# Four small edits behind the attention of a four-layer convolution kernel: picks by a replacing instruction, two statistics, gate columns, and the order of the stores

## The chip, the cores and the metric

The kernel runs on one core of one Trainium2 chip, as one launch. The metric is the device time of that launch in microseconds, the median of three runs. The core's engines are TensorE (matmuls, with their weight loads), VectorE, ScalarE, GpSimd and SyncE, which issues the DMAs. They run their own instruction streams and meet through semaphores.

## The reference

Four layers are applied one after the other to x of shape (2, 256, 64, 64), float32. The arithmetic below is cut to what the change touches.

```python
# layer 0: group norm, attention over 4096 positions in 4 heads, projection, residual
# layer 1: batch norm, depthwise 3x3 + pointwise convolution, linear attention, then
o = dw_sep_conv(o, out_dw, out_pw)
out = o + x
res = out
out = relu(batchnorm(out, bn2_g, bn2_b))        # statistics over both images
x = einsum('bchw,oc->bohw', out, mlp_w) + res
# layer 2: a gate per position
q = einsum('ec,bcn->ben', Wq, xf) + bq;  k = einsum('ec,bcn->ben', Wk, xf) + bk
s = relu(einsum('e,ben->bn', wq_c, q) + einsum('e,ben->bn', wk_c, k))
# ... x + Wexp (s * sum of v) / n + bexp
# layer 3: groups of 8 channels picked by correlation
x_n = x_flat / max(norm(x_flat), 1e-12)
cos = einsum('bcn,bdn->cd', x_n, x_n) / B
_, idx = top_k(-abs(cos).T, 8)                  # per channel
gs = s + s[:, idx[:, 1:]].sum(-1)               # the channel and its picks 1 to 7
gsq = sq + sq[:, idx[:, 1:]].sum(-1)
# mean, var from gs, gsq over 8*H*W; x_hat = (x - mean) * rsqrt(var + eps), gamma, beta
```

## The kernel before, in words

The image stays on the chip as X, 128 partitions by image b, channel tile k or m (two of 128 channels each) and 4096 positions. A block is 512 positions (TB); there are eight a image (NTB). PSUM is used as eight banks of 128 x 512.

Layer 0 fills most of the time and is not touched. In layer 1 `convolve(n)` on TensorE runs a depthwise convolution (L1694), ScalarE and VectorE take its banks into the tile Z (L732, L1128), and `pointwise(b)` multiplies Z by the pointwise weights, block by block, two output tiles m a block and banks of two blocks in turn (L1781). It waits for a block's adds only two blocks later. On VectorE `add_attention(b)` adds each product to X (L1261) and, one block behind, takes the statistics of the block before (`block_stats`, L1255), for both tiles; the last block's follow after the loop. After image 1, `batch_stats` aggregates them (L1094), ScalarE takes the root (L715), and four VectorE operations make scale and shift (L1098 to L1101).

Then `layer2_weights` runs on both engines. On TensorE, once the weights are there, it makes the columns Wq^T wq_c and Wk^T wk_c in a bank not used by the pointwise product (L1800, L1801) and signals l2_a. VectorE copies the columns, spreads them over 128 columns (u_all, L1291), spreads two biases (L1292, L1293) and signals l2_b. These spread tiles lie in the first block of Z, which the pointwise product has read by then. TensorE multiplies them (L1805 to L1808), signals l2_a a second time, and VectorE makes three constants (L1295 to L1298) and signals l2_b a second time. Only then TensorE enters the mlp (L1819), whose inputs ScalarE makes as relu of the scaled X (L785), two tiles a block.

Layers 2 and 3 follow: gates, Gram matrix of transposed blocks (L1858), then cos (256 x 256, as two tiles of 128 x 256), made negative in absolute value. On VectorE, `max` finds the eight largest per row (L1382), `max_index` their places (L1385), a copy makes them floats (L1387). For each of the picks 1 to 7 and each of the tiles, a comparison of a counting row with the pick's place is added up in `pick` (L1392 for the first, L1394 for the other six), each round linked to the next by a semaphore. TensorE turns `pick` (L1886) and sums the groups' statistics with it (L1891).

At the end, ScalarE scales and shifts tile 0 (L819) and VectorE tile 1 (L1425), each in four halves of an image, in place in X; `store_out` on SyncE waits for each half and stores it (L513), eight transfers of 1 MB, image by image, tile 0 before tile 1.

Each engine runs its instructions in the order in which they are written; `link1` makes VectorE wait for its own last result.

Of the kernel before, what the change touches and what calls it, by code (L numbers as in the profile page):

```python
# [12 lines left out]
ALU = mybir.AluOpType  # L13
# [6 lines left out]
B, C, IMG = 2, 256, 64  # L20
HW = IMG * IMG
KT = C // P
# [75 lines left out]
E2 = C // 2  # L98

NSEL = C // 32  # L100
EPS_L3 = 1e-5
BIAS_RUN = (RS - 1) * TABLE + RS + (P // RS) * TABLE

# [19 lines left out]
def build(nc, x, w_qkv_t, w_proj_t, vectors, w1_t, w_out_t, mlp_t, k_norm, rel_table, w2_qk, w2_v_t, w2_exp_t, out):  # L123
    ctx = ExitStack()
    with ctx:
# [15 lines left out]
        def col(name, k=0, n=1):  # L141
            return vec[:, VEC[name] + k:VEC[name] + k + n]
# [121 lines left out]
        gram_s = carve(KT * C, "k", "c", k=KT)  # L264
        gram_01 = carve(P)
        cos = carve(KT * C, "k", "c", k=KT)
# [191 lines left out]
        def z_ready(n):  # L458
            return (n + 1) * CHUNKS * 2
# [5 lines left out]
        @block.sync  # L465
        def _(sp):
            for b in range(B):
                for k in range(KT):
                    for piece in range(X_PIECES):
                        cols = slice(piece * HW // X_PIECES, (piece + 1) * HW // X_PIECES)  # L470
                        sp.dma_start(X[:, b, k, cols], x_t[b, :, k, cols]).then_inc(x_loaded[b][k][piece], 16)
                if b == 0:
                    sp.dma_start(vec[:, :], vectors).then_inc(weights_loaded, 16)
                    sp.dma_start(wqkv[:, :, :], w_qkv_t.rearrange("(k p) o -> p k o", p=P)).then_inc(weights_loaded, 16)
                    sp.dma_start(wproj[:, :, :], w_proj_t.rearrange("(k p) o -> p k o", p=P)).then_inc(weights_loaded, 16)

            def load_weights():
                n = 0
                for dst, src in ((w1, w1_t), (w_out, w_out_t)):
                    for half in range(2):  # L480
                        for k in range(KT):
                            sp.wait_ge(exp_done, exps((HEADS - 1) * NTB + n // 2, n % 2 * NPAIR))
                            n += 1
                            turn = (half * KT + k) * QR
                            sp.dma_start(dst[turn:P, half, k, :], src[k * P:(k + 1) * P - turn, :])\
                                .then_inc(weights1_loaded, 16)
                            if turn:
                                sp.dma_start(dst[0:turn, half, k, :], src[(k + 1) * P - turn:(k + 1) * P, :])\
                                    .then_inc(weights1_loaded, 16)
            def load_late_weights():  # L490
                sp.wait_ge(bias_part, B * KT)
                for dst, src in ((w_mlp, mlp_t), (w2v, w2_v_t)):
                    sp.dma_start(dst[:, :, :], src.rearrange("(k p) o -> p k o", p=P)).then_inc(weights2_loaded, 16)
                sp.dma_start(w2q[:, :, :], w2_qk).then_inc(weights2_loaded, 16)
                sp.dma_start(w2e[:, :], w2_exp_t).then_inc(weights2_loaded, 16)

            def load_table():

                sp.dma_start(k_gb[:, :, :], k_norm).then_inc(weights1_loaded, 16)
                for r in range(P // RS):  # L500
                    if r >= TABLE_FIRST:
                        sp.wait_ge(q_ready, (r - TABLE_FIRST) * KT + 1)
                    first = rel_table[:, r * TABLE:r * TABLE + BIAS_RUN]
                    src = bass.AP(first.tensor, first.offset, [[1, RS], [TABLE * TABLE, HEADS1], [1, BIAS_RUN]])
                    sp.dma_start(table[r * RS:(r + 1) * RS, :, 0:BIAS_RUN], src).then_inc(table_loaded, 16)

            def store_out():
                for b in range(B):
                    for k in range(KT):
                        for half in range(2):  # L510
                            cols = slice(half * HW // 2, (half + 1) * HW // 2)
                            sp.wait_ge(out_ready[k], 2 * b + half + 1)
                            sp.dma_start(out_t[b, :, k, cols], X[:, b, k, cols]).then_inc(stored, 16)  # L513
                sp.wait_ge(stored, 16 * B * KT * 2)

            load_weights()
            sp.wait_ge(layer0_done, B)
            load_table()
            load_late_weights()
            store_out()  # L520
# [308 lines left out]
        def _(dve):  # L829
# [246 lines left out]
            def later_layers():  # L1076
                chain1 = [0]

                def link1(ins):

                    chain1[0] += 1
                    ins.then_inc(dve1_chain, 1)
                    dve.wait_ge(dve1_chain, chain1[0])
# [166 lines left out]
                def add_attention(b):  # L1250

                    def block_stats(i):
                        for k in range(KT):
                            dve.wait_ge(x_added, (b * NTB + i) * KT + KT + k + 1)
                            dve.bn_stats(stats1[:, k, b, i, :], X[:, b, k, i * TB:(i + 1) * TB]).then_inc(early_stats, 1)  # L1255

                    for i in range(NTB):
                        for m in range(KT):
                            dve.wait_ge(pw_ready, (b * NTB + i) * KT + m + 1)
                            xx = X[:, b, m, i * TB:(i + 1) * TB]  # L1260
                            dve.tensor_tensor(xx, bank[i % 2 * 2 + m][:, :], xx, ALU.add).then_inc(x_added, 1)  # L1261
                        if i > 0:
                            block_stats(i - 1)
                    block_stats(NTB - 1)

                def layer1():
# [16 lines left out]
                    dve.wait_ge(x_added, B * NTB * KT + KT)  # L1283
                    batch_stats("bn2_g", "bn2_b", 2)

                def layer2_weights():

                    dve.wait_ge(l2_a, 1)
                    link1(dve.tensor_copy(u_col[:, :], bank[6][:, 0:KT]))
                    for k in range(KT):  # L1290
                        dve.tensor_scalar(u_all[:, k, :], ones[:, :], u_col[:, k:k + 1], None, ALU.mult)  # L1291
                    dve.tensor_scalar(b2all[:, 0, :], ones[:, :], col("bq"), None, ALU.mult)  # L1292
                    dve.tensor_scalar(b2all[:, 1, :], ones[:, :], col("bk"), None, ALU.mult).then_inc(l2_b, 1)  # L1293
                    dve.wait_ge(l2_a, 2)
                    link1(dve.tensor_copy(c2[:, 2:3], bank[6][:, 8:9]))  # L1295
                    link1(dve.tensor_tensor(c2[:, 1:2], bank[6][:, 7:8], c2[:, 2:3], ALU.subtract))

                    dve.tensor_scalar(c2[:, 0:1], col("bv"), float(HW), None, ALU.mult).then_inc(l2_b, 1)  # L1298
                    dve.wait_ge(l2_b, 2)
# [42 lines left out]
                def layer3():  # L1342
# [42 lines left out]
                        last = dve.max_index(top_i[:, m, :], top[:, m, :], cos[:, m, :])  # L1385
                    link1(last)
                    link1(dve.tensor_copy(top_f[:, :, :], top_i[:, :, :]))  # L1387
                    for n in range(1, NSEL):
                        for m in range(KT):
                            one = top_f[:, m, n:n + 1]  # L1390
                            if n == 1:
                                last = dve.tensor_scalar(pick[:, m, :], count[:, :], one, None, ALU.is_equal)  # L1392
                            else:
                                last = dve.scalar_tensor_tensor(pick[:, m, :], count[:, :], one, pick[:, m, :],  # L1394
                                                                ALU.is_equal, ALU.add)
                        if n < NSEL - 1:
                            link1(last)
                    last.then_inc(pick_ready, 1)
                    for d in range(KT):
                        dve.wait_ge(pick_turned, d + 1)  # L1400
# [41 lines left out]
        def _(pe):  # L1442
# [233 lines left out]
            def later_layers():  # L1676
# [108 lines left out]
                def layer1():  # L1785
                    pe.wait_ge(border_ready, 4)
                    pe.wait_ge(diag_ready, 2 * KT * 9)
                    for b in range(B):
                        convolve(2 * b)
                        queries(b)  # L1790
                        keys(b)
                        pe.wait_ge(q_kept, (b + 1) * NTB * KT)
                        outputs(b)
                        pe.wait_ge(o_placed, (b + 1) * NTB * KT + KT)
                        convolve(2 * b + 1)
                        pointwise(b)

                def layer2_weights():
                    for k in range(KT):
                        pe.matmul(bank[6][:, k:k + 1], w2q[:, 0, k * P:(k + 1) * P], col("wq_c"), start=True, stop=False)  # L1800
                        last = pe.matmul(bank[6][:, k:k + 1], w2q[:, 1, k * P:(k + 1) * P], col("wk_c"),  # L1801
                                         start=False, stop=True)
                    last.then_inc(l2_a, 1)
                    pe.wait_ge(l2_b, 1)
                    pe.matmul(bank[6][:, 7:8], b2all[:, 0, :], col("wq_c"), start=True, stop=False)  # L1805
                    pe.matmul(bank[6][:, 7:8], b2all[:, 1, :], col("wk_c"), start=False, stop=True)
# [86 lines left out]
                    last.then_inc(group_sums, 1)  # L1893

                layer1()
                pe.wait_ge(weights2_loaded, 16 * 4)
                layer2_weights()
                pe.wait_ge(l2_b, 2)
                for b in range(B):
# [66 lines left out]
```

## Time and profile before

| | before |
|---|---|
| median of 3 runs | 3037.43 us (3037.29 to 3039.19) |
| the profiled execution's own time | 3039.17 us |
| its span, first to last instruction | 3037.4 us |
| TensorE matmul busy | 2912.1 us (96%) |
| VectorE busy | 2204.0 us (73%) |
| ScalarE busy | 1614.7 us (53%) |
| GpSimd busy | 1770.2 us (58%) |
| mean granted TensorE clock | 0.987 |

The granted clock is a share of full speed: 1.00 is 2.4 GHz, 0.50 is 1.2 GHz. Times in the views are microseconds from the start of the span. In the order of time, a piece shows its start, its length, engine, line, what it writes and reads, and in brackets how long the engine had been idle and what released it.

### The profile page before, as it was taken

The page shows a single profiled execution, that of the slowest core. Times are in us where ns is not written, and L with a number is a line of the kernel's source. Part 1 is how long each engine was busy: PE and PEld are TensorE (multiplying, and loading weights), DVE is VectorE, ACT ScalarE, POOL GpSimd, SP SyncE. Part 2 cuts the span into 40 slices and gives each one's busy share as a digit, 9 for nine tenths or more (in the row PEclk, how much of TensorE's full clock was granted, in tenths as well). Part 3 has the DMA queues.
Part 4 walks back from the last instruction along what each step waited for, and adds up shares of the span by engine and source line. Part 5 has one row for each costly group of instructions (what it writes and reads, how often), then busy time and mean ns, then how long its engine had stood idle before and what let it go on. Part 6 is the DMA issues. An engine that isn't in the chain of part 4 may idle for free.

```text
span 3037.4 us, 61696 instructions
## 1 busy us (share of the span) xinstructions
PE 2912.1 (96%) x25918; PEld 1591.2 (52%) x25918; DVE 2204.0 (73%) x2692; ACT 1614.7 (53%) x2746; POOL 1770.2 (58%) x840
## 2 busy tenths in 40 slices
PE   6999999999999999999999999999999989999994
PEld 4555555555555555555555556555555553645454
DVE  5788888868788888588888886888877555334554
ACT  5666666656666666366666665666555513121341
POOL 0777777767777777377777776777777720000000
PEclk9999999999999999999999999999999999999997
DMA  3000000000000000000000000000000011000002
GB/s 125 1 1 1 1 1 1 1 1 2 1 1 1 1 1 1 1 1 1 1 1 1 1 1 1 1 1 1 17 13 1 1 20 25 3 4 10 0 1 111
DMA packets 6627, 27.78 MB, mean 9 GB/s; under 512 B 864, under 2 KB 2272, under 8 KB 4320
## 3 DMA queue, kind: packets, MB, share of 16 engines
q1 hardware_dynamic: 6368, 24.00, 2.5%
q8 instruction: 203, 3.33, 0.5%
q14 instruction: 56, 0.46, 0.1%
HBM read 15.61 MB, written 8.39 MB: 8 GB/s over the span
## 4 chain that ended last, share of the span: by engine, by line
PE 93%; DVE 3%; issue 1%; ACT 1%; POOL 0%; DMA 0%; ACTq 0%; POOLq 0%; DVEq 0%
PE pvo L1590 31%; PE st L1580 29%; PE mx L1560 9%; PE misc L1549 3%; PE mx L1694 3%; PE mx L1858 1%; PE st L1694 1%; PE mx L1819 1%; PE st L1713 1%; PE mx L1713 1%; PE st L1609 1%; DVE arena L942 1%; PE st L1781 1%; PE misc L1600 1%; PE mx L1609 1%
## 5 line engine op out<-in xcount | busy, mean ns | idle before, releaser
L679 ACT ACTIVATE arena<-st 128x512 f32<-128x512 f32 x2048 | 1214.2, 596 | 855.4 <-PE st L1580 836.5
L597 POOL TENSOR_TENSOR arena<-arena 128x1024 f32<-128x1024 f32 x640 | 1512.4, 2363 | 83.6 <-ACT arena L679 38.3
L942 DVE TENSOR_REDUCE arena<-mx 128x1 f32<-128x1024 f32 x1024 | 1200.2, 1214 | 293.1 <-PE mx L1560 281.8
L1590 PE MATMUL pvo<-arena 128*64 128x256 f32 x8192 | 1285.7, 385 | 1.5 <-ACT arena L679 1.4
L1580 PE MATMUL st<-arena 128*64 128x512 bf16 x8192 | 1275.5, 380 | 4.9 <-ACT arena L679 4.2
L1590 PEld LDWEIGHTS pvo<-arena 128*64 128x64 f32 x8192 | 598.3, 136 | 421.5 <-issue 137.1
L1580 PEld LDWEIGHTS st<-arena 128*64 128x64 bf16 x8192 | 508.3, 110 | 357.5 <-issue 34.3
L593 POOL TENSOR_TENSOR arena<-arena 128x1024 f32<-128x1024 f32 x64 | 151.1, 2360 | 584.9 <-ACT arena L679 584.9
L1560 PE MATMUL mx<-arena 64*128 64x512 bf16 x2048 | 312.7, 382 | 12.9 <-DVE arena L942 12.9
L615 POOL IOTA arena<- 128x256 f32 x1 | 0.3, 345 | 364.5 <-DVE X L1261 364.5
L1560 PEld LDWEIGHTS mx<-arena 64*128 64x128 bf16 x2048 | 59.2, 94 | 224.2 <-issue 168.2
L966 DVE TENSOR_TENSOR arena<-arena 128x1024 f32<-128x1024 f32 x128 | 159.6, 1247 | 18.7 <-ACT arena L679 4.2
L962 DVE TENSOR_TENSOR arena<-arena 128x1024 f32<-128x1024 f32 x64 | 133.7, 2089 | 53.9 <-ACT arena L679 53.7
L980 DVE RECIPROCAL misc<-misc 128x128 f32<-128x128 f32 x128 | 113.7, 935 | 74.0 <-PE misc L1600 74.0
L1694 PE MATMUL mx<-arena 32*32 32x512 f32 x2304 | 151.5, 610 | 14.2 <-DVE arena L1118 9.5
L1694 PEld LDWEIGHTS mx<-arena 32*32 32x32 f32 x2304 | 89.4, 104 | 48.8 <-issue 17.5
L1549 PE MATMUL misc<-X,arena 128*64 128x512 f32 x448 | 108.5, 605 | 0.0
L921 DVE SCALAR_TENSOR_TENSOR arena<-misc,arena 64x512 bf16<-64x512 f32 x112 | 83.9, 749 | 13.5 <-ACT arena L628 11.8
L600 POOL TENSOR_TENSOR arena<-arena 128x512 f32<-128x512 f32 x64 | 82.8, 1294 | 5.0
L634 ACT ACTIVATE arena<-arena 64x512 bf16<-64x512 bf16 x128 | 80.4, 628 | 3.3
L1694 PE MATMUL pvo<-arena 32*32 32x512 f32 x576 | 79.8, 625 | 0.0
L1694 PE MATMUL misc<-arena 32*32 32x512 f32 x576 | 79.7, 624 | 0.0
(270 smaller groups left out, 1984.5 us busy)
## 6 DMA issues: line engine op xcount, KB each, us to landing
X<-in_x SPq DMA_DIRECT2D x8, 1024.0 KB, 12.6
out<-X SPq DMA_DIRECT2D x8, 1024.0 KB, 9.2
arena<-in_rel_table SPq DMA_DIRECT2D x8, 364.5 KB, 5.6
arena<-in_w_qkv_t SPq DMA_DIRECT2D x1, 768.0 KB, 11.9
arena<-in_w_t SPq DMA_DIRECT2D x2, 288.0 KB, 3.0
arena<-in_w_t SPq DMA_DIRECT2D x1, 384.0 KB, 3.2
arena<-in_w_t SPq DMA_DIRECT2D x2, 192.0 KB, 3.3
arena<-in_w_proj_t SPq DMA_DIRECT2D x1, 256.0 KB, 12.1
```

The lines of the kernel that those rows point to most:

```text
L593: pool.tensor_tensor(acc_pool[:, :, :], prob[:, 0, :, :], prob[:, 1, :, :], ALU.add).then_inc(pool_sums, 2)
L597: pool.tensor_tensor(acc_pool[:, :, :], acc_pool[:, :, :], prob[:, j % NBUF, :, :], ALU.add).then_inc(pool_sums, 1)
L679: act.activation(prob[:, j % NBUF, c % 2, :], st[:, c % 2, :], ACT.Exp, scale=SCALE0).then_inc(exp_done, 1)
L942: dve.tensor_reduce(part_max[:, u % SUBS, u // SUBS:u // SUBS + 1], mx[u % 2][:, :, :].rearrange("p r n -> p (r n)"), AX.X, ALU.max).then_ ...
L962: dve.tensor_tensor(acc_dve[:, :, :], prob[:, (j - 1) % NBUF, :, :], prob[:, j % NBUF, :, :], ALU.add).then_inc(dve_sums, 2)
L966: dve.tensor_tensor(acc_dve[:, :, :], acc_dve[:, :, :], prob[:, j % NBUF, :, :], ALU.add).then_inc(dve_sums, 1)
L980: dve.reciprocal(inv[:, cols], misc[:, cols]).then_inc(inv_ready, 1)
L1549: last = pe.matmul(misc[cols, :], w_head[:, k, cols], X[:, hh // NH, k, tb * TB:(tb + 1) * TB], start=(k == 0), stop=(k == KT - 1))
L1560: last = pe.matmul(mx[u % 2][:, r, :], q_hh[rows, q_block(g, s * P, P)], k_hi[hh % 2][rows, first:first + TB], start=True, stop=True, tile ...
L1580: last = pe.matmul(st[half * DH:(half + 1) * DH, c % 2, :], k_side[par][:, first_key:first_key + DH], q_side[:, q_block(g)], start=(k_side ...
L1590: last = pe.matmul(pvo[half * DH:(half + 1) * DH, 0:QB], v_sb[:, c, h * DH:(h + 1) * DH], prob[:, j % NBUF, c % 2, half * QB:(half + 1) * QB],
L1694: last = pe.matmul(part[to:to + QR, :], diag[n % 2][src, k, t, :], H[src, k, i * ROWS + dy:(i + 1) * ROWS + dy, dx:dx + IMG], start=(t == ...
```

## The change

Four edits. The picks are found by replacing the eight largest values of each row of cos by 0.5 in a copy, and one comparison leaves out the first of them: all other values are zero or negative, so a place counts as picked where the copy is greater than the row's flag for the first place. In `add_attention` the statistics of the block before stand between the two adds of a block. The columns of layer 2 are made in `gate_columns`, ahead of the pointwise product of image 1, and spread by `spread_weights` behind the adds of that image's second block; the rest of `layer2_weights` stays. The stores go half by half, tile 1 before tile 0.

```diff
+PICKED = 0.5
@@ store_out
                 for b in range(B):
-                    for k in range(KT):
-                        for half in range(2):
+                    for half in range(2):
+                        for k in reversed(range(KT)):
                             cols = slice(half * HW // 2, (half + 1) * HW // 2)
                             sp.wait_ge(out_ready[k], 2 * b + half + 1)
@@ add_attention, VectorE
                             dve.tensor_tensor(xx, bank[i % 2 * 2 + m][:, :], xx, ALU.add).then_inc(x_added, 1)
-                        if i > 0:
-                            block_stats(i - 1)
+                            if i > 0 and m == 0:
+                                block_stats(i - 1)
+                        if b == B - 1 and i == 1:
+                            spread_weights()
                     block_stats(NTB - 1)
@@ VectorE
-                def layer2_weights():
+                def spread_weights():
                     dve.wait_ge(l2_a, 1)
...
                     dve.tensor_scalar(b2all[:, 1, :], ones[:, :], col("bk"), None, ALU.mult).then_inc(l2_b, 1)
+
+                def layer2_weights():
                     dve.wait_ge(l2_a, 2)
@@ layer3, VectorE
-                    for n in range(1, NSEL):
-                        for m in range(KT):
-                            one = top_f[:, m, n:n + 1]
-                            if n == 1:
-                                last = dve.tensor_scalar(pick[:, m, :], count[:, :], one, None, ALU.is_equal)
-                            else:
-                                last = dve.scalar_tensor_tensor(pick[:, m, :], count[:, :], one, pick[:, m, :],
-                                                                ALU.is_equal, ALU.add)
-                        if n < NSEL - 1:
-                            link1(last)
+                    for m in range(KT):
+                        last = dve.match_replace(gram_s[:, m, :], top[:, m, :], cos[:, m, :], PICKED)
+                    link1(last)
+                    for m in range(KT):
+                        last = dve.scalar_tensor_tensor(pick[:, m, :], count[:, :], top_f[:, m, 0:1], gram_s[:, m, :],
+                                                        ALU.is_equal, ALU.is_lt)
                     last.then_inc(pick_ready, 1)
@@ layer1, TensorE
                         convolve(2 * b + 1)
+                        if b == B - 1:
+                            pe.wait_ge(weights2_loaded, 16 * 4)
+                            pe.wait_ge(z_by_act, z_ready(2 * B - 1))
+                            pe.wait_ge(z_by_dve, z_ready(2 * B - 1))
+                            gate_columns()
                         pointwise(b)
@@ TensorE
-                def layer2_weights():
+                def gate_columns():
                     for k in range(KT):
                         pe.matmul(bank[6][:, k:k + 1], w2q[:, 0, k * P:(k + 1) * P], col("wq_c"), start=True, stop=False)
                         last = pe.matmul(bank[6][:, k:k + 1], w2q[:, 1, k * P:(k + 1) * P], col("wk_c"),
                                          start=False, stop=True)
                     last.then_inc(l2_a, 1)
+
+                def layer2_weights():
                     pe.wait_ge(l2_b, 1)
@@ TensorE, the order of the stages
                 layer1()
-                pe.wait_ge(weights2_loaded, 16 * 4)
                 layer2_weights()
```

## Rows read from the trace of the kernel before

**Rows 1.** The page: busy time, share of the span and instructions of each engine.
```profile
PE 2912.1 (96%) x25918; PEld 1591.2 (52%) x25918; DVE 2204.0 (73%) x2692; ACT 1614.7 (53%) x2746; POOL 1770.2 (58%) x840
```

**Rows 2.** Chain of waits, layer 1's end: start, length, engine and line.
```profile
2799.38 3.67 PE st L1781 x8
2803.05 3.43 PE mx L1781 x8
...
2827.12 0.69 DVE X L1261
```

**Rows 3.** Order of time, from the last adds to the mlp.
```profile
2826.92 0.28 PE L1800 MATMUL pvo<-vec,arena 128*128 128x1 f32 x2
2827.51 0.36 PE L1801 MATMUL pvo<-vec,arena 128*128 128x1 f32 x2
...
2827.73 2.46 DVE L1255 BATCH_NORM_STATS2 stats<-X 128x6 f32<-128x512 f32 x4
...
2832.43 0.15 DVE L1289 COPY arena<-pvo 128x2 f32<-128x2 f32 x1
2832.55 2.93 ACT L785 ACTIVATE arena<-X,arena 128x512 f32<-128x512 f32 x4 [0.89 <-DVE arena L1101]
...
2833.21 0.28 DVE L1293 TENSOR_SCALAR arena<-ones,vec 128x128 f32<-128x128 f32 x1
...
2836.04 1.22 PE L1819 MATMUL mx<-arena 128*128 128x512 f32 x1 [0.63 <-DVE arena L1298]
```

**Rows 4.** Stretches, TensorE: from:to length, busy (instructions), granted clock, DMA.
```profile
2798.00:2799.40 1.40, 0.32 (x3) 1.00 0.00 0
2832.00:2836.00 4.00, 1.87 (x8) 0.50 0.00 0
2836.00:2842.00 6.00, 5.96 (x7) 0.50 0.00 0
```

**Rows 5.** The same view, other stretches about a fall of the clock.
```profile
2757.00:2758.00 1.00, 0.10 (x1) 1.00 0.00 0
2759.00:2760.00 1.00, 0.36 (x16) 1.00 0.00 0
2760.00:2763.00 3.00, 3.00 (x66) 0.53 0.00 0
2763.00:2764.00 1.00, 1.00 (x48) 0.70 0.00 0
2933.00:2937.00 4.00, 4.00 (x14) 0.50 0.00 0
```

**Rows 6.** Chain of waits through the picking.
```profile
3000.27 0.90 DVE arena L1385 x3
...
3001.40 0.63 DVE arena L1392 x2
...
3006.64 0.89 DVE arena L1394 x2
...
3007.57 0.70 PE st L1886 x2
```

**Rows 7.** Instructions of L1385 and L1392: shortest/median/longest ns.
```profile
L1385 DVE FIND_INDEX8 arena<-arena x2: 420/420/420, 3000.3 to 3000.7; 128x8 uint32<-128x256 f32 x2
L1392 DVE TENSOR_SCALAR arena<-arena x2: 348/351/354, 3001.4 to 3001.7; 128x256 f32<-128x256 f32 x2
```

**Rows 8.** Instructions of L819 and L1425, the last scaling of X.
```profile
L819 ACT ACTIVATE X<-X,arena x4: 2078/2080/2094, 3013.5 to 3019.5; 128x2048 f32<-128x2048 f32 x4
L1425 DVE TENSOR_SCALAR X<-X,arena x4: 1339/1340/1347, 3013.5 to 3017.3; 128x2048 f32<-128x2048 f32 x4
```

**Rows 9.** One stretch of the store: length, granted clock, DMA share, GB/s.
```profile
3016.50:3036.50 20.00, 0.50 1.01 417
```

**Rows 10.** Order of time on SyncE: the last weight load, the stores.
```profile
2733.05 0.43 SPq L495 DMA_DIRECT2D arena<-in_w_exp_t  x1
...
3015.63 9.25 SPq L513 DMA_DIRECT2D out<-X  x8
```

## The prediction

> **What bounds the kernel now.** I read the page first: TensorE is busy over 96% of the span [rows 1]. That share belongs to the attention of layer 0, which the change leaves alone. So I read only the three stretches that the edits touch, in the chain of waits, and then the order of time around them.
>
> The first is the end of layer 1. There the chain runs on TensorE through the pointwise product of image 1, one block of 512 columns each 3.43 us [rows 2]; VectorE adds and takes statistics behind it, waiting for TensorE each time. When the last product is out, the chain leaves TensorE: one add, four statistics (2.46 us), two aggregations, the batch-norm column arithmetic, then the spreading of layer 2's weights, eight one-column matmuls (L1805 to L1808), three small VectorE operations, and only at 2836.04 the first matmul of the mlp [rows 2, 3]. ScalarE's relus, which feed that matmul, begin at 2832.55 [rows 3]. The reader is to see that the mlp's input is there well before its start: the last to come is the constant of L1298, not the relu.
>
> The second is the picking in layer 3: from 3001.40 to 3007.57 one VectorE instruction after another, with TensorE waiting at the end [rows 6]. Nothing lies beside it.
>
> The third is the store. The DMA engines are fully busy from 3016.5 to 3036.5, at 417 GB/s [rows 9]; so the end is set by when the first transfer starts, and the first waits for ScalarE's 2.08 us on its tile, while VectorE's own takes 1.34 [rows 8].
>
> **The picks.** Removed: two L1392 and twelve L1394, 6.17 us of chain from 3001.40 to TensorE's start at 3007.57. Added: two replacing instructions, and two L1394-like operations. A pair of L1394 takes 0.89 us [rows 6]. The trace has no replacing instruction. The nearest row is its sibling on the same tile with the same eight values, the finding of indices at 0.42 us, whose pair with its two loads took 0.90 in the chain [rows 6, 7]. Lower bound: one plain comparing pass over 256 columns, 0.35 each [rows 7], so 0.7 a pair. Upper bound: eight such passes, 2.8 each, with the loads about 5.8 a pair. I take 0.90, as it is the same eight-value form. New stretch: 0.90 + 0.02 (one link) + 0.89 + 0.04 (waking TensorE) = 1.85. Gain 6.17 - 1.85 = 4.3 us (4.5 by the lower bound; by the upper 6.17 - 6.75, a loss of 0.6). The transposes after it meet the half clock as now, since TensorE still idles until then.
>
> The Trainium skill (Vector Engine (DVE) Microarchitecture Reference, section 3.9, on the match/index hardware) says that the replacing instruction compares the stream with all eight loaded values and swaps as it goes, while the finding one drains eight results besides. By that the pair would cost slightly under 0.90, and the sum would come out some hundredths shorter; no row here shows it.
>
> **Statistics at the end of layer 1.** The work stays; two of the last four statistics move ahead of the last add. Without other edits VectorE would go: add (7,0) when its product is out at 2825.40 (1.72 us, half a block, before 2827.12), then at a pitch of about 0.615 (the 2.46 us of four) statistics to 2827.24, the add (7,1) there, 0.12 after its product is out, then two statistics ending 2829.14 instead of 2830.19 [rows 2, 3]. Aggregation starts 1.04 us earlier. In the other blocks VectorE has about 2.6 us of work in 3.43 (two adds, two statistics), and TensorE needs an add only two blocks later, so the later add (i,1) costs nothing; without that second buffer it would cost 0.25 a block. Image 0 has its next convolution behind it, whose second chunk alone waits for the adds: nothing.
>
> **Columns in the pointwise product.** The eight passes of L1800 and L1801 go from behind the last product, where VectorE's tail covered them, to ahead of the first, where TensorE is the chain: after the same wait for Z. They took 0.95 us at full clock (2826.92 to 2827.87) [rows 3]; at half clock the like eight took 1.87 [rows 4]. I take 0.95, because the clock there is full [rows 4], and keep 1.87 for the range. So the 1.04 of the statistics is nearly spent: aggregation starts 0.09 earlier.
>
> In return VectorE's spreading (2832.43 to about 2833.5, 1.07 us [rows 3]) moves behind block 1's adds. It makes VectorE some 0.3 us late there, which the 0.8 of slack per block takes up. The wait it brings (l2_a) is long met. The tail's matmuls L1805 to L1808 then run behind the last product, under VectorE's statistics. What comes last is now the relu: two of four in 2.93 us, begun at 2832.55, end at 2834.06; with 0.04 to wake and 0.09 earlier the mlp starts at 2834.0 instead of 2836.04, a gain of 2.0 us (1.1 with 1.87 for the columns). VectorE's three small operations end near 2833.0, under the relus. The last of the weights' DMAs was issued at 2733.05 [rows 10], 66 us before the pointwise product; the wait for them costs nothing ahead of it either.
>
> **The store.** Both scalings begin together; the first issue, now at 3015.63 [rows 10], comes 2.08 - 1.34 = 0.74, about 0.75 us earlier, at 3014.88. The later tiles are on time, one transfer taking 2.5 us of the 20: ScalarE's first is ready at 3015.6, its last near 3021.6 (3019.5 + 2.08), while the eighth transfer is due about 3033 [rows 8, 9]. SP issues the same eight transfers.
>
> **Sum.** 4.3 + 2.0 + 0.75 = 7.1 us, against the profiled execution's own 3039.17 (its span is 3037.4, 1.8 less; the median of the runs is 1.74 below it): 3032.1.
>
> **The clock's share.** That execution sits at the top of the three runs shown (3037.29 to 3039.19). In it the clock fell in the idle stretch ahead of the mlp, and the mlp ran its first 6 us at 1.2 GHz [rows 4], which cost some 3.0 us; the Gram products ran 4 us so at least [rows 5]. The convolution at 2760 was back at 2.4 GHz after 3.4 us [rows 5]. If such stretches lie between 3.4 and 6 us, each costs 1.7 to 3.0, which is about the runs' spread of 1.9 us. The shorter idle stretch (about 4.9 us instead of 5.7) does not save the fall: it fell also behind 2.5 us without matmuls, 2757.1 to 2759.6 [rows 5]. So I expect the same spread around the new start times: 3030.2 to 3032.1, and I say 3031.0.
>
> **Rivals.** 0.2%, 6.1 us, is about what a measurement of this kernel can tell; from 3037.43 the bound lies at 3031.4.
> The replacing instruction makes eight passes: 5.8 instead of 0.9, so 3031.0 + 4.9 = 3035.9. For it: not in the trace. Against: the finding instruction handles eight values in 0.42 [rows 7].
> The clock falls under the columns: ahead of the pointwise product TensorE idles 1.1 us and would now do 0.95 us of one-column work. A fall costs 1.7 to 3.0, so about 3033.4. Against: the idle 1.1 us here left the clock full, and where it fell after a short gap, at 2757, the gap was 2.5 us, more than the 2.0 of idle and columns together [rows 4, 5].
> The Trainium skill (TensorE: Matmul & The Clock Gate, section "A second HAM failure mode") has a kernel in which short idles between groups of matmuls throttle the clock again; by that rule this rival would come true, and the rows so far don't bear it out.
> The clock stays full over the shorter gap: the mlp's 3.0 us come back, 3032.1 - 3.0 = 3029.1, or down to 3028.4 with the Gram's shorter stretch. Against: the fall at 2760.
> The store gains nothing, because something other than its first start holds it: 3031.0 + 0.75 = 3031.8. Against: full engines from start to end [rows 9].
> Slower: the fall under the columns doesn't end before the mlp, so that the pointwise product of 27.7 us runs at half clock: 3031 + 27.7 = 3058.7. It decides from 14 us of busy half clock, 7.1 / 0.5. Against: the longest such stretch here is 6 us [rows 4].
>
> **How the numbers follow.** My forecast 0.70 (its own band 3030.2 to 3032.1; as the median run lies at the low end of the spread, 0.46 of it below 3031.4 and 0.24 above), full clock over the gap 0.08, fall under the columns 0.07, eight passes 0.06, no gain from the store 0.05 (0.02 below the bound), half clock throughout 0.04. Faster 0.46 + 0.08 + 0.02 = 0.56; same 0.24 + 0.07 + 0.06 + 0.03 = 0.40; slower 0.04. The range goes from the full-clock case, 3028.4, to the dearer end of a fall under the columns, 3031.0 + 3.0 = 3034.0, which also holds the forecast's upper end with the columns at 1.87 (3032.1 + 0.9); eight passes and the half clock throughout lie outside.
>
> **What would show it.** In the changed kernel: two replacing instructions near 0.42 each and TensorE's transposes 1.85 us after the conversion to floats; L1261's last add with two statistics behind it; the first pointwise matmul about 0.95 us after the last Z copy; the mlp released by ScalarE's relu, not by VectorE's constant; the first store 1.4 us after the last column arithmetic, and full DMA engines after it. It goes wrong most likely by the clock: a half-clock stretch in the pointwise product, or a change of the length of the one in the mlp.

## The result, and the profile after

The changed kernel takes 3031.27 us in the median of 16 runs, the kernel before, run beside it, 3037.72. The ratio is 0.9976, 95% interval 0.9967 to 0.9984: faster by 0.24%, between 5 and 10 us. Forecast were 3031.0 us. The changed kernel's profiled execution took 3032.36 us, its span is 3030.6, against 3037.4.

Cut at the same events, the two spans differ as follows.

| stretch | before, us | after, us | difference |
|---|---|---|---|
| start to the last copies of Z | 2797.94 | 2797.27 | -0.67 |
| last copies of Z to the mlp's first matmul | 38.10 | 37.73 | -0.37 |
| mlp | 58.20 | 56.61 | -1.59 |
| gates, to the first Gram product | 38.64 | 38.63 | -0.01 |
| Gram and cos, to the picking | 68.52 | 69.44 | +0.92 |
| picking, to TensorE's start | 6.17 | 1.85 | -4.32 |
| statistics of the groups, to the last scaling | 5.94 | 5.93 | -0.01 |
| last scaling to the end | 23.89 | 23.14 | -0.75 |
| sum | 3037.4 | 3030.6 | -6.8 |

TensorE's busy time is the same as before [rows 1]: nothing was taken from it. The page of the changed kernel, busy time and share:

```profile
PE 2912.0 (96%) x25918; PEld 1590.9 (52%) x25918; DVE 2200.3 (73%) x2684; ACT 1615.3 (53%) x2746; POOL 1770.6 (58%) x840
```

The picking in the chain of waits of the changed kernel, which answers to [rows 6]:

```profile
2999.68 0.89 DVE arena L1394 x3
...
3000.59 0.89 DVE arena L1397 x2
...
3001.53 0.70 PE st L1894 x2
```

and its replacing instructions, shortest, median and longest in ns, beside [rows 7]:

```profile
L1394 DVE MATCH_VALUE_LOAD arena<-arena x2: 80/86/92, 2999.7 to 3000.1; 128x8 f32 x2
L1394 DVE MATCH_REPLACE8 arena<-arena x2: 407/408/408, 2999.8 to 3000.1; 128x256 f32<-128x256 f32 x2
```

From 2999.68 to 3001.53 is 1.85 us, the sum of the prediction. One replacing instruction takes 0.408 us, the finding one 0.420: near the 0.35 of one plain pass, and far from the 2.8 of eight.

The end of layer 1 in the chain of the changed kernel, beside [rows 2]. L1806 and L1807 are the columns, L1782 the pointwise product, L1827 the mlp:

```profile
2798.70 0.35 PE pvo L1806 x2
...
2799.50 0.22 PE pvo L1807 x2
2799.72 5.24 PE st L1782 x8
2804.96 3.43 PE mx L1782 x8
...
2829.20 0.59 DVE X L1262
2829.79 1.20 DVE stats L1256 x2
...
2831.09 1.04 DVE arena L1095 x2
...
2833.34 1.53 ACT arena L786 x2
...
2835.00 5.12 PE mx L1827 x8
```

Two statistics, not four, stand behind the last add, and the relu (L786) releases the mlp, no longer VectorE's constant. But the first block of the pointwise product takes 5.24 us instead of 3.67 [rows 2]. The view by stretches of the changed kernel (length, TensorE busy and instructions, granted clock, DMA) says why:

```profile
2799.00:2800.00 1.00, 1.00 (x8) 1.00 0.00 0
2800.00:2801.00 1.00, 1.00 (x3) 0.68 0.00 0
2801.00:2803.00 2.00, 2.00 (x3) 0.50 0.00 0
2803.00:2804.00 1.00, 1.00 (x3) 0.61 0.00 0
...
2835.00:2837.00 2.00, 2.00 (x3) 0.50 0.00 0
2837.00:2838.00 1.00, 1.00 (x3) 0.54 0.00 0
```

The clock fell to 1.2 GHz right behind the columns and stayed there some 3.4 us. The mlp, on the other hand, ran only 2.9 us at half clock, against 6 [rows 4]: its first block took 5.12 us instead of 6.69. The line of the kernel before is

```profile
2836.04 6.69 PE mx L1819 x8
```

The two cancel, 1.57 us each. The 0.92 that the Gram lost is the clock too. The first Gram products ran 3.2 us at half clock instead of 4.8, which gave 0.8 back; but between the two images' Gram products the clock fell for some 3.4 us, which cost 1.7, where it had not fallen before:

```profile
2963.30:2964.30 1.00, 0.73 (x4) 0.95 0.03 8
2964.30:2967.30 3.00, 3.00 (x12) 0.50 0.00 0
```

The store in order of time, beside [rows 8, 10]: the first transfer is issued 1.38 us after the scaling begins, instead of 2.12, and the span ends 21.76 us after it, as before (21.77).

```profile
3007.46 8.05 ACT L820 ACTIVATE X<-X,arena 128x2048 f32<-128x2048 f32 x4 [1.23 <-DVE arena L1420]
3007.46 5.12 DVE L1426 TENSOR_SCALAR X<-X,arena 128x2048 f32<-128x2048 f32 x4
3008.84 8.75 SPq L514 DMA_DIRECT2D out<-X  x8
```

### The profile page after: what moved, and what is told of

The parts are those of the page before. It is cut to its first block, busy times and chain, and to the rows that moved or that the text cites. A ratio compares the mean times of both kernels' runs of the same rounds, so it can differ in the third digit from the quotient of the medians.

```text
span 3030.6 us, 61689 instructions
## 1 busy us (share of the span) xinstructions
PE 2912.0 (96%) x25918; PEld 1590.9 (52%) x25918; DVE 2200.3 (73%) x2684; ACT 1615.3 (53%) x2746; POOL 1770.6 (58%) x840
## 4 chain that ended last, share of the span: by engine, by line
PE 93%; DVE 3%; issue 1%; ACT 1%; POOL 0%; DMA 0%; ACTq 0%; POOLq 0%; DVEq 0%
PE pvo L1591 31%; PE st L1581 29%; PE mx L1561 9%; PE misc L1550 3%; PE mx L1695 3%; PE mx L1866 1%; PE st L1695 1%; PE st L1782 1%; PE mx L1827 1%; PE st L1714 1%; PE mx L1714 1%; PE st L1610 1%; DVE arena L943 1%; PE mx L1610 1%; PE misc L1601 1%
```

## The experiments

The theory to test: each edit acts at its own place, as priced; and the columns, set right behind TensorE's 1.1 us of waiting, let the clock fall. Its rival: that fall comes by chance of the execution, with or without the columns. Runs of one kernel differ by 2 us and more, so effects of 1 us are read from the profile, from the last copies of Z to a later event; that leaves out layer 0, whose length differs from run to run (the last copies of Z begin between 2795 and 2805 us in these profiles). "Z to mlp" is this stretch to the mlp's first matmul, 38.10 us in the kernel before and 37.73 in the changed one. The clock is still at half there, so a second stretch, "Z to block", goes on to the end of the mlp's first block: 44.79 us before (2842.73 less 2797.94), 42.85 in the changed kernel. Ratios are to runs of the kernel before beside them.

**The picks alone.** The kernel before with this edit:

```diff
-                    for n in range(1, NSEL):
...
+                    for m in range(KT):
+                        last = dve.match_replace(gram_s[:, m, :], top[:, m, :], cos[:, m, :], PICKED)
```

> Only the replacing instruction, everything else as before. Theory P (the picking chain is on the path alone, and the changed kernel's profile shows two replacing instructions of 0.41 us): 4.3 us less than before, about 3033.2, with TensorE's transposes 1.85 us after the copy to floats. Rival Q (part of it is given back where TensorE meets the half clock or in the store): under 3.5 us less.

Measured: 3034.2 us, ratio 0.9985 (0.9975 to 0.9995). In its chain of waits the picking takes 1.86 us:

```profile
3001.20 0.89 DVE arena L1390 x3
...
3002.12 0.89 DVE arena L1393 x2
...
3003.06 0.70 PE st L1883 x2
```

Z to mlp stays 38.10. From the last copies of Z to the end it is 235.1 us instead of 239.5, 4.3 less. Theory P holds: the picks carry more than half of the gain.

**The statistics alone.** The kernel before with

```diff
-                        if i > 0:
-                            block_stats(i - 1)
+                            if i > 0 and m == 0:
+                                block_stats(i - 1)
```

> The kernel before with two of the last four statistics moved ahead of the last add, nothing else. Theory P: the aggregation starts 1.04 us earlier behind the last copy of Z (31.3 us instead of 32.35), everything after it as much, about 3036.7. Rival V (VectorE's later second adds hold TensorE back in the pointwise product): the blocks take more than 3.43 us and the gain is lost.

Measured: 3036.28 us, ratio 1.0002 (0.9993 to 1.0011), which can't tell 1 us from nothing. In order of time and in the chain its last copies of Z and its aggregation are:

```profile
2797.62 1.29 DVE L1128 COPY arena<-mx 128x512 f32<-128x512 f32 x2 [7.56 <-PE mx L1694]
```

```profile
2828.85 1.04 DVE arena L1094 x2
```

That is 31.23 us, against 32.35 (2830.29 less 2797.94) before: 1.12 less, and Z to mlp is 36.97, 1.13 less. The blocks stay at 3.43. Theory P holds at its place, but not in what follows it ("everything after it as much"). The mlp's first block is shorter too:

```profile
2834.59 5.53 PE mx L1819 x8
```

Z to block is 42.50, 2.29 less than before, and from the last copies of Z to the end it is 236.6 us, 2.9 less than 239.5. The difference is the clock's.

**The store alone.** The kernel before with

```diff
-                    for k in range(KT):
-                        for half in range(2):
+                    for half in range(2):
+                        for k in reversed(range(KT)):
```

> The kernel before with the order of the stores alone changed. Theory P: the first transfer starts 0.75 us earlier and the last ends so much earlier, about 3036.9; the stretch from the first issue to the span's end stays 21.8 us. Rival S (the stores' end is held by something else): nothing, the stretch from the first issue grows to 22.5 us.

Measured: 3038.2 us, ratio 1.0005 (0.9996 to 1.0014): no difference that the times could show. In order of time:

```profile
3010.89 8.05 ACT L819 ACTIVATE X<-X,arena 128x2048 f32<-128x2048 f32 x4 [1.23 <-DVE arena L1419]
...
3012.27 8.75 SPq L513 DMA_DIRECT2D out<-X  x8
```

From the scaling to the issue 1.38 us, from the issue to the span's end (3034.1) 21.8, as the theory had it; from the scaling to the end 23.2 instead of 23.9.

**The columns alone.** The kernel before with the move of the columns and of their spreading:

```diff
+                        if b == B - 1:
...
+                            gate_columns()
                         pointwise(b)
```

> The kernel before with the columns and their spreading moved, nothing else. Theory C (the columns cost 0.95 us on the path, the tail gets 2.0 us shorter by the relu's release, and the light work lets the clock fall ahead of the pointwise product in about every execution, 1.6 to 1.7 us): 1.0 us less by place, 0.6 more by the clock, so within 1 us of the kernel before, with the granted clock at 0.50 in the first pointwise block. Theory P (no fall): 1.0 us less, the first block 3.7 us.

Measured: 3037.81 us, ratio 0.9998 (0.9989 to 1.0007). The chain:

```profile
2800.68 5.24 PE st L1786 x8
...
2837.08 6.32 PE mx L1831 x8
```

The first block takes 5.24 us again, at a granted clock down to 0.50, and Z to mlp is 38.86, 0.76 more than before (Z to block 45.18, 0.39 more). Theory C holds.

**The columns put back behind.** The changed kernel with

```diff
-                        if b == B - 1:
...
-                            gate_columns()
...
                 layer1()
+                pe.wait_ge(weights2_loaded, 16 * 4)
+                gate_columns()
                 layer2_weights()
```

and the spreading behind the batch statistics.

> The changed kernel with the columns and their spreading put back behind the pointwise product; picks, statistics and store stay. Theory P (columns ahead of the product cost 0.95 us and spare 3 us of tail, so 1.0 us net with the statistics' 1.04 kept): 1.0 us more than the changed kernel, 6.1 less than before; first block of the pointwise product 3.7 us at full clock; the mlp released by VectorE's constant, some 8.0 us after the last product. Rival C (the columns ahead of the product make the clock fall, 1.6 us in the one profile): no more than the changed kernel, or up to 0.6 us less.

Measured: 3030.77 us, ratio 0.9972 (0.9962 to 0.9982), not slower than the changed kernel. The chain:

```profile
2799.24 3.67 PE st L1781 x8
...
2829.03 1.05 DVE arena L1095 x2
...
2834.78 5.50 PE mx L1821 x8
```

Z to mlp is 36.98: without the columns' move it is 0.75 us shorter than with it, and Z to block, at 42.48, is 0.37 shorter. The forecast gave the move 1.0 us of gain. So rival C was right about this edit.

**The columns six times.** The changed kernel with five more, unneeded, rounds of the same matmuls ahead of the columns:

```diff
+                            for _ in range(5):
+                                columns_again()
                             gate_columns()
```

> The changed kernel with the columns computed six times over in a row, the output unchanged. Theory C (one-column matmuls count as idle for the clock): the granted clock falls to 0.50 during these 48 passes or right behind, the later passes take twice as long, and the first pointwise blocks run at half clock, 6 to 9 us more than the changed kernel. Rival W (they count as work): the clock stays 1.00 through them, 5 x 0.88 = 4.4 us more.

Measured: 3040.21 us, ratio 1.0003 (0.9991 to 1.0015): by the medians 8.9 us more than the changed kernel, by the ratios 8.2. The chain (first the rounds, then the first pointwise block) and the view by stretches:

```profile
2800.16 0.22 PE pvo L1809 x2
...
2807.72 0.43 PE pvo L1815 x2
2808.15 5.19 PE st L1782 x8
```

```profile
2802.00:2808.00 6.00, 6.00 (x29) 0.50 0.00 0
2808.00:2811.00 3.00, 3.00 (x5) 0.50 0.00 0
2811.00:2812.00 1.00, 1.00 (x3) 0.83 0.00 0
```

TensorE counts as fully busy from 2802 to 2808, yet the clock fell in this work and did not come back during 6 us of it; it came back 3.2 us into the wide pointwise product. These one-column matmuls did not hold the clock. Theory C, against W.

**The columns earlier.** The changed kernel with the columns made as soon as their bank is free, two copies of Z before the last:

```diff
-                            pe.wait_ge(z_by_act, z_ready(2 * B - 1))
-                            pe.wait_ge(z_by_dve, z_ready(2 * B - 1))
+                            pe.wait_ge(z_by_act, z_ready(2 * B - 1) - 2)
+                            pe.wait_ge(z_by_dve, z_ready(2 * B - 1) - 2)
                             gate_columns()
```

> The changed kernel with the columns made before the wait for the last copies of Z, where TensorE idles 1.1 us; nothing is left out. Theory P: the columns' 0.95 us comes off the path, so 1.0 us less than the changed kernel, and the clock stays full, as in the kernel before. Theory C (the columns' light work right ahead of the product is what lets the clock fall): 1.0 us less plus up to 1.6, the first block back at 3.7 us. Rival R (the fall depends on when the idle stretch meets the chip's own time, not on the columns): the fall can be there with this kernel too.

Measured: 3029.66 us, ratio 0.9969 (0.9957 to 0.9980). The chain:

```profile
2795.70 0.31 PE pvo L1806 x2
...
2796.79 3.67 PE st L1782 x8
...
2830.51 6.33 PE mx L1827 x8
```

The columns lie under the copies, the first block takes 3.67 us, and Z to mlp is 35.15: 2.58 less than in the changed kernel, 1.0 by the place and 1.6 by the clock. Z to block is 41.48, 1.37 less. The interval of the ratio overlaps with the changed kernel's.

**The gap filled.** The changed kernel with one wide matmul, whose result nobody reads, in the 1.1 us ahead of the columns; the columns stay where they are:

```diff
+                            pe.wait_ge(z_by_act, z_ready(2 * B - 1) - 2)
+                            pe.wait_ge(z_by_dve, z_ready(2 * B - 1) - 2)
+                            pe.matmul(bank[7][:, :], w_out[:, 0, 0, 0:P], w_out[:, 0, :, :].rearrange("p k c -> p (k c)"),
+                                      start=True, stop=True)
                             pe.wait_ge(z_by_act, z_ready(2 * B - 1))
```

> The changed kernel with one matmul of full width (0.86 us, its result read by nobody) put into the 1.1 us in which TensorE waits for the last copies of Z; the columns stay behind the wait. Theory C (it is idle and light work together that let the clock fall): the first pointwise block takes 3.5 to 3.7 us instead of 5.24, the clock stays 1.00, 1.6 us less from the last copy of Z to the end than the changed kernel at equal clock later on. Rival L (the light work alone does it): still 5.2 us.

Measured: 3030.32 us, ratio 0.9975 (0.9966 to 0.9984). The chain:

```profile
2805.76 1.06 PE misc L1801 x2
...
2807.88 3.54 PE st L1782 x8
```

No fall: 3.54 us instead of 5.24, and Z to mlp is 36.04, 1.69 less than in the changed kernel (Z to block 41.92, 0.93 less; the ratio of the times, 0.9975 against 0.9976, does not show it). The idle gap alone, in the kernel before, left the clock full as well. So here it took both, the idle gap and the light work behind it; rival L falls. In all, the first pointwise block was slow in three of three profiles with the columns behind an unfilled gap, and in none of the ten others, the one before and nine experiments. The rival of chance falls as well, for this kernel: in the three profiles the fall comes at the same place, 3.1 to 3.2 us behind the start of the last copies of Z, and what another timing would do is not shown.

**What an earlier mlp is worth.** The views by stretches show where the clock came back in the mlp; the time at half clock in a stretch follows from its granted clock. In the kernel before and the one with the columns early:

```profile
2842.00:2843.00 1.00, 1.00 (x3) 0.95 0.00 0
```

```profile
2835.00:2836.00 1.00, 1.00 (x3) 0.57 0.00 0
```

That is at 2842.1 and 2835.9: 44.2 and 40.5 us behind the start of the last copies of Z. It is 40.5 to 40.7 in all five profiles with the statistics moved (the changed kernel, the statistics alone, the columns behind, the columns early, the gap filled), though the mlp starts anywhere from 35.2 to 37.7 there, and 44.0 to 44.2 in all four without (the kernel before, the picks, the store and the columns alone). So an earlier start of the mlp put more of its first block at half clock, and about half of what Z to mlp shows was lost again; and with the statistics moved the clock came back 3.5 us earlier, which the forecast had not priced. Why it did is not shown.

**Work ahead of the mlp, and ahead of the Gram.** The columns early, and five wide matmuls with unread results while TensorE waits for the relu (run twice); in a second kernel five more around the first transposes of layer 3:

```diff
                 layer2_weights()
+                idle_work(5)
                 pe.wait_ge(l2_b, 2)
...
+                    idle_work(3)
                     pe.wait_ge(x3_ready, B * NTB * KT)
...
+                        if n == 0:
+                            idle_work(2)
                         gram(n)
```

> The kernel with the columns made early, and five matmuls of full width, whose results nobody reads, while TensorE waits for the first relu (4.3 us of an idle stretch of 5.2). Theory C (idle or light work lets the clock fall, wide work holds it): the clock stays 1.00 through the stretch, the first mlp block takes 3.4 to 3.7 us instead of 6.3, 1.7 to 3.0 us less than with the columns early. Rival T (the fall at the mlp costs nothing that isn't given back at the next stage): under 1 us less.

> The same kernel as with full-width work ahead of the mlp, for more runs. Theory C: first mlp block 3.7 us again, 1.5 to 3 us less than the kernel with the columns early, about 3027.5. Rival T: about 3029.5, as without that work.

> As the one with work ahead of the mlp, and also three such matmuls behind the last gate and two behind the first transposes, where TensorE idles 3.3 and 2.3 us ahead of the Gram products. Theory C: the clock stays 1.00 there too, another 1.5 to 2.5 us less, about 4 us less than with the columns early in all. Rival T: the work ahead of the Gram delays the transposes by what it saves, no less than with the mlp alone.

Measured ahead of the mlp alone: 3027.96 and 3026.18 us, ratios 0.9962 (0.9948 to 0.9976) and 0.9963 (0.9949 to 0.9976). This is the quickest of the kernels, beyond the changed one, with which its interval overlaps. In the first, the wide work in order of time, and the mlp in the chain:

```profile
2835.15 4.54 PE L1821 MATMUL misc<-arena 128*128 128x512 f32 x10
```

```profile
2840.51 3.67 PE mx L1832 x8
```

The clock stays full and the first mlp block takes 3.67 us instead of 6.33; from the last copies of Z to the end it is 228.0 us in both runs, against 230.9 with the columns early. Theory C.

With work ahead of the Gram too: 3027.87 us, ratio 0.9966 (0.9954 to 0.9978), no gain more. By stretches:

```profile
2931.00:2935.00 4.00, 4.00 (x28) 1.00 0.02 4
...
2962.00:2965.00 3.00, 2.48 (x8) 0.50 0.01 3
```

The Gram now begins at full clock, where it was at 0.50 [rows 5]; but in this execution the clock fell between the two images, 31 us later, as in the changed kernel. Whether the filled work made that fall likelier is open: one profile can't tell it.

## Why the prediction came out right, and which step failed

- **The picks**: 4.32 us measured, 4.3 forecast; the replacing pair as the finding pair. That the row of the sibling instruction was the right one to take, and not a plain pass or eight of them, is shown by its 0.408 us. The Trainium skill (Vector Engine (DVE) Microarchitecture Reference, section 3.9) describes one comparison with all eight values on the way; the trace agrees, slightly under the finding one's 0.420.
- **The statistics**: 1.12 us measured alone up to the aggregation, 1.04 forecast. The pointwise product was not held back.
- **The store**: 0.75 us in the profile, as forecast. The end followed the first start, at full DMA engines (0.99 busy from 3010.5 to 3030.0).
- **The columns: this step failed.** "I take 0.95, because the clock there is full" took the clock of the kernel before for that of the changed one. The columns cost 1.0 us and 1.6 more, as they let the clock fall; together with the tail's shortening the move is a loss of 0.75 us where 1.0 of gain was forecast. Up to the end of the mlp's first block the loss is 0.4. The rival "the clock falls under the columns", with a chance of 0.07, is what happened, in all three profiles with the columns behind an unfilled gap. Its reason against, that the one fall behind a short gap had 2.5 us of gap, was a bound drawn from a single fall. Its price, 1.7 to 3.0, was a little high: 1.57.
- The Trainium skill (TensorE: Matmul & The Clock Gate, section "A second HAM failure mode") tells of a kernel whose short idles between groups of matmuls throttle the clock again, and the prediction set that aside. The traces agree in part: 1.1 us of idle alone left the clock at 1.00 in the kernel before, and with 1.0 us of one-column matmuls behind it the clock fell and 1.57 us were lost.
- **The clock's share** made the sum come out nevertheless. Of the 7.1 us, 1.6 were lost at the columns. In the profiled execution the mlp gave 1.6 back and the Gram took 0.9. The forecast took the length of the half clock in the mlp as a spread from run to run that the edits leave alone ("I expect the same spread around the new start times"). In the profiles it goes with the order of layer 1 instead: the first mlp block takes 6.61 to 6.69 us in the three profiles with layer 1 as before, 6.32 with the columns alone, 5.53 and 5.50 in the two with only the statistics moved there. So the mlp's gain came with the statistics' edit, and it made good what the columns lost: up to the end of that block 1.94 us were gained where 2.0 were forecast, by two errors that cancel. The Gram's second fall is in two of the thirteen profiles, the changed kernel's and the one with work ahead of the Gram. The agreement to 0.3 us in the median is therefore partly luck.
- The mlp's release by the relu came as said, and so did the fall of the clock in the idle stretch ahead of it.

## What to carry to other kernels

Small matmuls moved off a tail are not free at the place to which they go: look whether the array idles right ahead of it, and put them into the wait, not behind it. A clock read from the trace of the kernel before holds only as long as the pattern of work around it stays. An earlier start at half clock was worth only half of what it seemed; so measure a part up to an event behind the clock's return. Where edits are worth a microsecond each, time the sum and read the parts from one event to another in the profile.

## What the runs showed of the hardware

With the columns made six times, the profile counts TensorE as busy in the one-column matmuls, but the granted clock fell to 0.50 during them and stayed there for 6 us. 4.5 us of wide matmuls with unread results, put into the idle stretch of 5.2 us ahead of the mlp, kept it at 1.00 and took 2.7 us off the mlp's first block. Replacing the eight largest values in 128 x 256 float32 took 0.408 us, less than one addition of a comparison on the same tile (0.48).
